# A sign buffer of a depthwise convolution laid out channel by channel

**Trace summary.** The page is one execution under the profiler, slowest core; times in us unless marked ns, Lnnn a source line. Parts: engine busy times, 40 slices in busy tenths (PEclk is TensorE's granted clock), DMA queues, the critical chain, the costliest instruction groups (busy, mean ns, idle before and its releaser), DMA issues.

```text
span 1523.7 us, 32179 instructions
## 1 busy us (share of the span) xinstructions
PE 1310.0 (86%) x12800; PEld 1298.3 (85%) x12800; DVE 903.2 (59%) x1062; ACT 530.1 (35%) x1281; POOL 4.2 (0%) x18
## 2 busy tenths in 40 slices
PE   0999989979987889798799879898987998798992
PEld 0999989979987889798799879898987998798992
DVE  6666656646654556466766556565655665465661
ACT  0443434333342333333233333333332334233340
POOL 1000000000000000000000000000000000000000
PEclk9999989988986989698879969897888898788996
DMA  9999999999999999999999999999999999999997
GB/s 223 232 261 277 281 262 282 271 274 278 264 282 268 257 282 277 281 281 276 271 281 276 299 270 289 266 269 283 277 288 271 272 278 287 275 273 275 284 268 213
DMA packets 807521, 414.20 MB, mean 272 GB/s; under 512 B 4236, under 2 KB 807052, under 8 KB 807388
## 3 DMA queue, kind: packets, MB, share of 16 engines
q1 hardware_dynamic: 807388, 412.09, 110.0%
HBM read 206.55 MB, written 205.52 MB: 270 GB/s over the span
## 4 chain that ended last, share of the span: by engine, by line
DMA 54%; SPq 27%; PE 14%; issue 2%; ACT 1%; DVE 1%; ACTq 0%
DMA out_dram<-slots 48%; SPq L130 16%; PE conv L259 13%; SPq L134 10%; DMA slots<-x_dram 6%; ACT unread L211 1%; PE averages L237 1%; SPq L160 1%; DVE slots L317 0%; DVE bands L276 0%; SPq L168 0%; SPq L139 0%; ACTq L210 0%; ACT stats L203 0%
## 5 line engine op out<-in xcount | busy, mean ns | idle before, releaser
L259 PE MATMUL conv<-signs,bands 112*128 112x112 fp8e4 x12288 | 1292.2, 281 | 5.9 <-issue 5.9
L259 PEld LDWEIGHTS conv<-signs,bands 112*128 112x128 fp8e4 x12288 | 1255.1, 119 | 8.4 <-issue 8.3
L317 DVE TENSOR_TENSOR slots<-slots,conv 112x896 f32<-112x896 f32 x512 | 556.8, 1088 | 450.8 <-PE conv L259 450.1
L211 ACT ACTIVATE unread<-slots 112x896 uint8<-112x896 f32 x512 | 481.8, 942 | 211.2 <-DMA slots<-x_dram 210.9
L307 DVE TENSOR_SCALAR signs<-slots,stats 112x896 fp8e4<-112x896 f32 x512 | 348.4, 681 | 128.4 <-ACT stats L203 128.4
L203 ACT COPY stats<-averages 112x2 f32<-112x2 f32 x256 | 41.0, 160 | 742.5 <-PE averages L237 742.5
L237 PEld LDWEIGHTS averages<-stats,averager 112*112 112x112 f32 x512 | 84.8, 210 | 187.3 <-ACT unread L211 117.2
L237 PE MATMUL averages<-stats,averager 112*112 112x2 f32 x512 | 84.9, 235 | 178.3 <-ACT unread L211 148.1
L211 ACT ACTIVATION_READ_ACCUMULATOR unread<-slots 112x1 f32 x512 | 96.0, 187 | 0.0
L300 DVE TENSOR_TENSOR bands<-mask,pattern 112x672 uint32<-112x672 uint32 x32 | 25.9, 850 | 0.0
L279 DVE TENSOR_SCALAR bands<-bands 112x6144 f32<-112x6144 f32 x1 | 3.4, 3359 | 11.1 <-DMA bands<-kern_dram 11.1
(11 more groups left out here) (5 smaller groups left out, 0.5 us busy)
## 6 DMA issues: line engine op xcount, KB each, us to landing
slots<-x_dram SPq DMA_DIRECT2D x128, 1568.0 KB, 14.6
out_dram<-slots SPq DMA_DIRECT2D x128, 1568.0 KB, 14.4
bands<-kern_dram SPq DMA_DIRECT2D x6, 126.0 KB
bands<-kern_dram SPq DMA_DIRECT2D x2, 84.0 KB
bands<-kern_dram SPq DMA_DIRECT2D x2, 42.0 KB
```

The lines of the kernel that those rows point to most:

```text
L211: nc.scalar.activation(unread[:, g % 2, :, :], slots[:, slot, :, g * GC:(g + 1) * GC], ACT.Copy, accum_out=stats[:, slot, g:g + 1]).then_i ...
L259: product = nc.tensor.matmul(sums_to[:, c, 0:W], bands[:, at:at + FULL], signs[:, g % SIGN_BUFS, dw:dw + W, c], start=dw == 0, stop=dw == ...
L317: nc.vector.tensor_tensor(here, here, buffer[0:H, :, 0:W].rearrange("p c w -> p w c"), ALU.add).then_inc(added, 1)
```

**Old kernel.**

| | before |
|---|---|
| time, median of 2 runs | 1515.55 us (1512.06 to 1519.05) |
| the profiled execution's span | 1523.7 us |
| TensorE matmul busy | 1310.0 us (86%) |
| VectorE busy | 903.2 us (59%) |
| ScalarE busy | 530.1 us (35%) |
| moved by DMA | 414.20 MB, mean 272 GB/s |

**Task.**

```python
def ste_sign(x):
    return jnp.where(x >= 0, jnp.ones((), x.dtype), -jnp.ones((), x.dtype))

def _L0_conv_ref(x, kernel):
    xq = ste_sign(x)
    kq = ste_sign(kernel)
    kh, kw, C, mult = kernel.shape
    rhs = kq.reshape(kh, kw, 1, C * mult)
    return jax.lax.conv_general_dilated(xq, rhs, window_strides=(1, 1), padding='SAME',
        feature_group_count=C, dimension_numbers=('NHWC', 'HWIO', 'NHWC'))

def _gn(v, G=32, eps=1e-5):
    B_, H_, W_, C_ = v.shape
    g = v.reshape(B_, H_, W_, G, C_ // G)
    m = jnp.mean(g, axis=(1, 2, 4), keepdims=True)
    s = jnp.var(g, axis=(1, 2, 4), keepdims=True)
    return ((g - m) / jnp.sqrt(s + eps)).reshape(v.shape)

x = x + _L0_conv_ref(_gn(x), L0_conv_kernel)
```

**Change tried.** The sign buffer's last two dimensions change places: before, the 8 channels of a column were neighbours in memory; after, the 114 columns of a channel are. VectorE still reads and computes the same elements in the same order, and now writes neighbouring elements 114 bytes apart; a matmul's 112 moving columns, which lay 8 bytes apart, are now consecutive bytes. The two border memsets write 8 single bytes instead of 8 consecutive ones.

```diff
-        signs = sb("signs", [H, SIGN_BUFS, W + 2, GC], FP8)
+        signs = sb("signs", [H, SIGN_BUFS, GC, W + 2], FP8)
...
-                nc.gpsimd.memset(signs[:, b, 0, :], 0.0)
-                nc.gpsimd.memset(signs[:, b, W + 1, :], 0.0).then_inc(borders_ready, 1)
+                nc.gpsimd.memset(signs[:, b, :, 0:1], 0.0)
+                nc.gpsimd.memset(signs[:, b, :, W + 1:W + 2], 0.0).then_inc(borders_ready, 1)
...
-                                                       signs[:, g % SIGN_BUFS, dw:dw + W, c],
+                                                       signs[:, g % SIGN_BUFS, c, dw:dw + W],
...
-                nc.vector.tensor_scalar(signs[:, g % SIGN_BUFS, 1:W + 1, :],
+                nc.vector.tensor_scalar(signs[:, g % SIGN_BUFS, :, 1:W + 1].rearrange("p c w -> p w c"),
```

**Predicted.** The prediction took the transfers as the bound: 1515.55 us plus about 1 us, for two slower signs where the last three units start, gave about 1517 us, 8 times in 10 between 1500 and 1540 us.

**Effect.** Run time went up by 10.7%.

| | before | after |
|---|---|---|
| time, median | 1515.55 us | 1677.69 us (2 runs, 1676.94 to 1678.44) |
| ratio after / before | | 1.107, interval 1.101 to 1.112 |
| the profiled execution's span | 1523.7 us | 1676.7 us |
| VectorE busy | 903.2 us (59%) | 1610.2 us (96%) |
| mean granted TensorE clock (share of 2.4 GHz) | 0.877 | 0.538 |

A ratio compares means that leave out runs over 1.5% above the fastest of their kernel, so it can differ a little from that of the medians.

The account below looks back on a forecast made before the run.

Parts of the forecast that it names:

- The transfers bound the kernel before: Over the whole span, one DMA queue keeps sixteen engines full; transfers with their issue hold 81% of the last-ending chain.
- TensorE's share of the chain that ends last: TensorE was said to hold 14% of that chain of waits, most in the last three units, after the final load.
- the last 145 us or so: The kernel's end, claimed to be the only part following TensorE; a 5% gain there would be 7 us.
- A matmul's pace stays at 101 ns whatever the spacing of its bytes: In the convolution, TensorE was to keep about 101 ns per matmul, 2.43 us per group of 24.
- the weight loads were busy as long as the matmuls: On TensorE, new weights are loaded for every matmul; the change leaves these loads alone, so the pace was expected to stay.
- A scattered sign takes about 1030 ns: VectorE's sign was to rise from 681 ns at the pattern write's 1.15 ns per element, adding 180 us over 512 signs.
- The price came from the pattern's write: Another VectorE fp8 write, 2351 ns for 2048 elements, was taken as the rate for the sign's scattered bytes.
- VectorE has room, 450 us of waiting for TensorE: Per group, VectorE was to need 2.12 us with the add, under TensorE's 2.43 us, so waiting would absorb slower signs.
- The strongest way to end slower: A 2.2 us sign write makes a VectorE group 3.3 us, about 1720 us total; slower by over 2% had 0.10.

**Why the prediction was wrong.**

The main cause is the sign's write. Its 896 bytes per partition, which lay side by side in eights, now land one by one, 114 bytes apart, and the sign went from 681 to 2401 ns as recorded. With the following add, a group needs 3.06 us of VectorE, more than the 2.96 us per group in which the whole kernel ran before. With this write alone put into the kernel before, it took 1685.55 us against 1513.72 us; with the matmuls' new reading alone it took 1511.73 us. (In these two kernels the matmuls convolve bytes of mixed-up channels; they serve for the time alone.)

Point by point:

- **The transfers bound the kernel before.** This held. With the consecutive reading alone the convolution's busy time fell by 40%, from 1292.2 to 772.8 us, and the time stayed (ratio 0.998); ScalarE's wait for loads grew by 368 us. One reading beside it was off: the forecast took most of TensorE's share of the chain that ends last for the last 145 us or so, behind the final load. That share is about 213 us over the span, of which only about 79 us lie behind 1350 us, and the final load landed at 1446 us. It changed nothing in the sum.
- **A matmul's pace stays at 101 ns whatever the spacing of its bytes.** This failed. At full clock it is 98 ns with bytes 8 apart and 55 to 57 ns with consecutive bytes. That the weight loads were busy as long as the matmuls was taken as a sign that they set the pace; with the new reading alone their busy time fell as well, from 1255.1 to 725.0 us. The miss moved nothing: with the new reading alone the time stayed, as the transfers held the end.
- **A scattered sign takes about 1030 ns.** This is the step that sank the forecast. The price came from the pattern's write, 2351 ns for 2048 elements. But that instruction writes 64 consecutive bytes at a time; it is its read that jumps. It priced a jumping read, and for that it was a good row: with the sign rewritten so that its read jumps and its write doesn't, it took 976 ns. A jumping byte write costs more than twice that. The code of line L283 in the kernel before shows which side jumps. With a sign of 976 ns the kernel took 1515.64 us, so with a cost as forecast the rest of the reasoning held.
- **VectorE has room, 450 us of waiting for TensorE.** The room was real, and the added work was larger than it. VectorE's busy time grew by 1610.2 - 903.2 = 707 us. Its idle time fell from 1523.7 - 903.2 = 620.5 us to 1676.7 - 1610.2 = 66.5 us, and so took up 554 us of it; the other 153 us are the growth of the span.
- **The strongest way to end slower: a sign of 2.2 us, and about 1720 us.** This is what happened, with too low a chance: ending over 2% slower had 0.10. It came out at 1677.69 us as the add starts before the sign's record ends: a group takes 3.06 us and not the 3.3 us of the sum.

TensorE's clock fell too, from a mean of 0.877 to 0.538. It fell some 15 us behind the first sign, after TensorE had begun to wait for signs between groups (1.52 us ahead of one group). It is no cause of the loss: at half clock a group of 24 matmuls takes 2.40 us, still less than VectorE's 3.06 us, and VectorE waited for matmuls 0.6 us in all.

The Trainium skill, "Advanced Engine Details and Errata", section Memory Cachelines, says that SBUF has 16-byte lines and that a stream which goes to another line at each access pays a penalty; by that rule, a sign that writes one byte per line should slow down, and the trace agrees (681 to 2401 ns). The same section has it that at least two hits on a line are needed to absorb the latency. Two hits weren't enough here, in two places: with the bytes of two channels side by side the sign still took 1218 ns, and matmul columns 8 bytes apart, two to a line, took 98 ns where columns 4 bytes apart or closer took about 55 to 57.

**What to carry to other kernels.**

A layout has a reader and a writer: before turning it for the one, price the other by its innermost stride, and take that price from a row whose jumping side is the same (a jumping read says little about a jumping write). Here a compromise serves both: with the bytes of four channels side by side the sign took 678 ns, as fast as before, and the matmuls came down to about 56 ns at full clock, though with the transfers as the bound it was worth less than 1% (1509.31 against 1513.72 us). An engine that waits much of its time for another has room only up to the pace of whatever bounds the kernel, so compare its new time per step with that pace (3.06 against 2.96 us), not its busy share with 100%.

**What the runs showed of the hardware.**

- VectorE writing single bytes 114 bytes apart: three signs back to back took 6.38 us, 2.13 us each, or 2.4 ns per element; with 8 neighbours together 681 ns, or 0.76 ns. The Trainium skill, "Vector Engine (DVE) Microarchitecture Reference", section 5.2, has 2.5 ns per column for 4-byte words whose destination steps by 24 words at every element; this kernel's bytes cost about the same.
- Matmuls whose columns lie 8 bytes apart kept their pace at either clock. In the kernel before, 48 of them took 5.07 us at full clock (from 45.63 us on) and 5.07 us at half clock (from 622.04 us on). With consecutive columns 24 of them took 1.36 us at full and 2.40 us at half clock, so there the clock matters. The lines of the kernel before, start and duration in us, and the windows, with the clock third from the end:

```profile
45.63 5.07 PE L259 MATMUL conv<-signs,bands 112*128 112x112 fp8e4 x48
...
622.04 5.07 PE L259 MATMUL conv<-signs,bands 112*128 112x112 fp8e4 x48
```

```profile
44.00:48.00 4.00, 4.00 (x43) 4.00 (x41) 2.61 (x4) 2.03 (x5) 0.00 (x0) 1.00 1.20 249
48.00:52.00 4.00, 4.00 (x43) 4.00 (x41) 2.95 (x4) 1.16 (x4) 0.00 (x0) 1.00 1.19 255
...
622.04:626.93 4.89, 4.89 (x49) 4.89 (x49) 2.37 (x3) 2.06 (x5) 0.00 (x0) 0.50 1.19 270
```

- Records of consecutive VectorE instructions can overlap: behind a scattered write the add's record grew from 1088 to 1463 ns in the mean, though at 623 us the next sign started 1.23 us after it, before a record of 1.30 us had ended. Busy time of the engine, not the sum of the groups, gives the time per step.
